# Feed-forward chunks 4 to 7 for both batch rows at once with stationary weights, and two-pass Hadamard products for six of their pieces, in a decoder layer in fp32 precision

**Profiler page.** One profiled execution on the slowest core, in us unless ns is written; L12 is line 12 of the kernel. 1 busy time (PEld: TensorE's weight loads), 2 busy tenths in 40 slices (PEclk: granted clock), 3 DMA queues, 4 the chain that ended last, 5 costly groups with the idle time before them and its releaser, 6 DMA issues.

```text
span 194.6 us, 3603 instructions; the slowest of 8 cores (192.6 to 194.7 us)
## 1 busy us (share of the span) xinstructions
PE 187.9 (97%) x1434; PEld 149.8 (77%) x1434; DVE 139.5 (72%) x258; ACT 99.5 (51%) x184; POOL 26.1 (13%) x48
## 2 busy tenths in 40 slices
PE   8896999999999999999999999999999999999994
PEld 8796877988877788778777677777777777777773
DVE  0754549998974854979497797898787699898202
ACT  3336675887673742385463654456757564714000
POOL 1620000562153200610002100300000000000000
PEclk9999999999999999999999999999999999999999
DMA  5898969999845000850169100600689100000101
GB/s 126 182 235 202 283 167 256 269 267 231 227 145 202 15 0 0 209 226 3 46 226 322 60 0 3 216 2 0 216 291 314 45 0 0 0 3 0 47 0 47
DMA packets 9603, 24.73 MB, mean 127 GB/s; under 512 B 1655, under 2 KB 3159, under 8 KB 9588
## 3 DMA queue, kind: packets, MB, share of 16 engines
q1 hardware_dynamic: 9348, 24.45, 43.9%
q10 hardware_dynamic: 240, 0.07, 0.2%
HBM read 24.06 MB, written 0.46 MB: 126 GB/s over the span
## 4 chain that ended last, share of the span: by engine, by line
PE 86%; DMA 7%; DVE 3%; ACT 2%; SPq 1%; issue 0%; DVEq 0%; ACTq 0%
PE bank L86 20%; PE bank L88 20%; PE bank L87 19%; DMA raw<-in_wk 5%; PE bank L362 4%; PE bank L489 3%; PE bank L445 3%; PE bank L433 3%; PE bank L449 3%; DMA x<-in_x 2%; PE bank L404 2%; PE bank L483 2%; DVE stage L939 2%; PE bank L397 2%; PE bank L412 1%; DVE slot_lo L867 1%
## 5 line engine op out<-in xcount | busy, mean ns | idle before, releaser
L867 DVE TENSOR_TENSOR slot_lo<-raw,slot_hi 128x1024 fp32r<-128x1024 f32 (+1 forms) x40 | 48.9, 1235 | 11.2 <-ACT slot_hi L635 11.1
L635 ACT ACTIVATE slot_hi<-raw 128x1024 fp32r<-128x1024 f32 (+1 forms) x40 | 40.7, 1032 | 8.1 <-DMA raw<-in_wk 4.1
L86 PE MATMUL bank<-slot_hi,xt_hi 128*112 128x512 f32 x88 | 38.4, 437 | 0.2 <-DVE slot_lo L867 0.2
L88 PE MATMUL bank<-slot_hi,xt_lo 128*112 128x512 f32 x88 | 34.7, 394 | 0.0
L87 PE MATMUL bank<-slot_lo,xt_hi 128*112 128x512 f32 x88 | 34.6, 393 | 0.0
L86 PE MATMUL bank<-slot_hi 128*128 128x376 f32 (+1 forms) x56 | 21.3, 380 | 0.1
L87 PE MATMUL bank<-slot_lo,slot_hi 128*128 128x376 f32 (+1 forms) x56 | 20.2, 361 | 0.0
L88 PE MATMUL bank<-slot_hi,slot_lo 128*128 128x376 f32 (+1 forms) x56 | 20.1, 360 | 0.0
L88 PEld LDWEIGHTS bank<-slot_hi,xt_lo 128*112 128x112 f32 x88 | 15.3, 174 | 5.0
L86 PEld LDWEIGHTS bank<-slot_hi,xt_hi 128*112 128x112 f32 x88 | 15.4, 175 | 4.0 <-DVE slot_lo L867 0.4
L87 PEld LDWEIGHTS bank<-slot_lo,xt_hi 128*112 128x112 f32 x88 | 15.5, 176 | 3.2
(11 more groups left out here) (119 smaller groups left out, 321.8 us busy)
## 6 DMA issues: line engine op xcount, KB each, us to landing
raw<-in_f SPq DMA_DIRECT2D x16, 512.0 KB, 7.2
raw<-in_g SPq DMA_DIRECT2D x8, 512.0 KB, 6.1
raw<-in_ctx SPq DMA_DIRECT2D x4, 375.0 KB, 8.3
raw<-in_wq SPq DMA_DIRECT2D x4, 256.0 KB, 5.9
raw<-in_wk SPq DMA_DIRECT2D x2, 512.0 KB, 9.3
raw<-in_wv SPq DMA_DIRECT2D x2, 512.0 KB, 10.7
raw<-in_xk SPq DMA_DIRECT2D x2, 512.0 KB, 6.0
raw<-in_wo SPq DMA_DIRECT2D x8, 128.0 KB, 7.2
```

The costliest lines, as they stand in the source:

```text
L86: pe.matmul(out, w[0], m[0], start=start, stop=False, **kind)
L88: return pe.matmul(out, w[1], m[0], start=False, stop=stop, **kind)
L635: act.activation(hi, src, ACT.Copy).then_inc(s["split_hi"], 1)
L867: dve.tensor_tensor(lo, src, f32(hi), ALU.subtract).then_inc(s["split_lo"], 1)
```

**Old kernel.**

- median of 3 runs: 197.93 us (196.16 to 198.52)
- profiled execution: 196.87 us; span of its slowest core 194.7 us
- spans of the cores: 192.6 to 194.7 us, granted TensorE clock 1.00 on all
- TensorE busy: 187.9 us, 97% of the span
- VectorE busy: 139.5 us, 72%
- ScalarE busy: 99.5 us, 51%
- TensorE on the chain that ended last: 86%
- 155 to 170 us: TensorE, VectorE, ScalarE busy: 15.00, 12.92, 9.38 us of 15.00 us
- 170 to 185 us: the same: 15.00, 10.53, 2.61 us of 15.00 us

**Task.**

```python
x = x + self_attention(_layernorm(x))            # x: 16 x 112 x 512, fp32
x = x + cross_attention(_layernorm(x), ctx_2048, mask)
x = x + ffn(_layernorm(x))

def ffn(x, W1, W2, W3):                          # W1, W3: 2048 x 512; W2: 512 x 2048
    up_gate = jnp.einsum('bsd,hd->bsh', x, W1)
    up_lin = jnp.einsum('bsd,hd->bsh', x, W3)
    hidden = jax.nn.silu(up_gate) * up_lin
    hidden = fwht(hidden)                        # over h = 2048, scaled by 1/sqrt(2048)
    return jnp.einsum('bsh,dh->bsd', hidden, W2)
```

**Patch.** Chunks 4 to 7 are computed for both batch rows at once: 128 hidden units of W1 and of W3 are stationary, and the 224 tokens of the two rows are moving, so that a piece has 24 matmuls of 224 columns and its result already has the hidden units on the partitions, with no transposes. There are still 16 pieces: row 0 chunks 0 to 3, eight pieces of chunks 4 to 7 (two tiles each), row 1 chunks 0 to 3. For pieces 4 to 9 ScalarE and VectorE also split the gated product into hi and lo, and the Hadamard product is two rounded matmuls with a rounded Hadamard matrix; pieces 10 and 11 keep one fp32 matmul. The combining steps for these chunks act on both rows at once. The input of row 1 is transposed one piece earlier, the down weights take the slots of chunks 4 to 7, and the schedule of the splits changes.

The diff, without blank lines and cut to its core:

```diff
@@ -37,31 +37,37 @@
 PIECES = FT // W2T
 UNITS = NB * HQ
 TILES = NB * KT
-TS = 5
-ITEMS = [(j, c) for j, chunks in ((0, range(TS)), (1, range(TS - 1)), (0, range(TS, CHUNKS)), (1, range(TS - 1, CHUNKS))) for c in chunks]
-LEVELS = [(width, j, n) for block in range(2) for j in range(NB)
-          for width, n in ((2, 2 * block), (2, 2 * block + 1), (4, block)) + ((8, 0),) * block]
+HALF = CHUNKS // 2
+WORK = [(0, c, None) for c in range(HALF)] + [(None, c, t) for c in range(HALF, CHUNKS) for t in range(2)] + [(1, c, None) for c in range(HALF)]
+DONE = [(0, c) for c in range(HALF)] + [(None, c) for c in range(HALF, CHUNKS)] + [(1, c) for c in range(HALF)]
+TURNS = [p for p, piece in enumerate(WORK) if piece[2] is None]
+TWO_PASS = range(HALF, HALF + 6)
+LEVELS = [(2, 0, 0), (2, 0, 1), (4, 0, 0), (2, None, 2), (2, None, 3), (4, None, 1), (8, 0, 0), (2, 1, 0), (2, 1, 1), (4, 1, 0), (8, 1, 0)]
...
-        "f6": 5, "f7": 0, "g0": 1, "g1": 3, "g2": 6, "g3": 2}
+        "f6": 5, "f7": 0, "g0": 7, "g1": 4, "g2": 5, "g3": 0}
 SPLITS = list(SLOT)
 SLOTS = 8
 FREE = {"xq": (("k_ready", 2),), "xo": (("q_ready", 2),), "f0": (("v_ready", 2),), "f1": (("ck_ready", 8),), "f2": (("y1_ready", 2),),
         "f3": (("cv_ready", 3),), "f4": (("cq_ready", 2),), "f5": (("cv_ready", 6),), "f6": (("cv_ready", 6),),
-        "f7": (("y2_ready", 2),), "g0": (("rows_ready", TS + 1),), "g1": (("rows_ready", TS + 2),),
-        "g2": (("rows_ready", TS + 3),), "g3": (("rows_ready", TS + 4),)}
+        "f7": (("y2_ready", 2),), "g0": (("rows_ready", HALF + 2),), "g1": (("rows_ready", HALF + 4),),
+        "g2": (("rows_ready", HALF + 6),), "g3": (("rows_ready", HALF + 8),)}
+COMPLETE = {7: 5, 9: 7, 11: 9, 12: 11}
 LATE_HI = {2: (("f5", 0),), 3: (("f5", 1),), 4: (("f6", 0),), 5: (("f6", 1),), 6: (("f7", 0), ("f7", 1)), 7: (("g0", 0),), 8: (("g0", 1),),
-           9: (("g1", 0), ("g1", 1)), 10: (("g2", 0),), 11: (("g2", 1),), 12: (("g3", 0),), 13: (("g3", 1),)}
-LATE_LO = {2: (("f5", 0),), 3: (("f5", 1),), 4: (("f6", 0),), 5: (("f6", 1),), 6: (("f7", 0), ("f7", 1)), 7: (("g0", 0),), 8: (("g0", 1),),
-           9: (("g1", 0),), 11: (("g1", 1), ("g2", 0)), 12: (("g2", 1),)}
+           9: (("g1", 0),), 10: (("g1", 1),), 11: (("g2", 0),), 12: (("g2", 1),), 13: (("g3", 0),), 14: (("g3", 1),)}
+LATE_LO = {3: (("f5", 0), ("f5", 1)), 4: (("f6", 0),), 5: (("f6", 1),), 6: (("f7", 0), ("f7", 1)), 7: (("g0", 0),), 8: (("g0", 1),),
+           9: (("g1", 0),), 10: (("g1", 1),), 11: (("g2", 0),), 12: (("g2", 1),)}
...
@@ -75,6 +81,10 @@
 def level_count(width, j, n):
     return 2 * LEVELS.index((width, j, n)) + 2
+def tokens(j):
+    return slice(0, PT) if j is None else slice(j * T, (j + 1) * T)
...
@@ -173,7 +184,10 @@
         hid = [over("hid_hi", "stage", 2 * FT * PT, [P, FT, PT], F32R), over("hid_lo", "stage", FT * PT, [P, FT, PT], F32R)]
         rows_h = stage[0:T, 10752:10752 + 2 * HC].rearrange("t (i n) -> t i n", n=HC)
         gs = stage[0:T, 11264:11264 + 2 * HC].rearrange("t (b n) -> t b n", b=2)
+        gc = stage[:, 11264:11264 + 2 * HC].rearrange("p (b n) -> p b n", b=2)[:, :, 0:PT]
         ht = stage[:, 11776:11776 + 2 * PT].rearrange("p (b n) -> p b n", b=2)
+        ht2 = [over(f"ht2_{part}", "stage", at, [P, 2, PT], F32R) for part, at in (("hi", 12224), ("lo", 12224 + 2 * PT))]
         bank = [scope.enter_context(nc.psum_tensor(f"bank{n}", [P, 512], F32)) for n in range(8)]
@@ -462,31 +476,59 @@
                                       False, c == KC - 1, skip_group_check=True)
                 last.then_inc(s["y2_ready"], 1)
...
+            def up(p, kcs):
+                j, c, tile = WORK[p]
+                w = chunk(c)
                 if p >= 4:
                     pe.wait_ge(s["rhf_done"], p - 3)
                 split_ready(f"f{c}")
                 for kc in kcs:
-                    last = three_pass(pe, bank[p % 4][0:T, :].rearrange("t (two d) -> t two d", two=2),
-                                      both(xt, slice(None), kc, slice(j * T, (j + 1) * T)), both(chunk(c), slice(None), kc), kc == 0, kc == KC - 1)
+                    if tile is None:
+                        last = three_pass(pe, bank[p % 4][0:T, :].rearrange("t (two d) -> t two d", two=2),
+                                          both(xt, slice(None), kc, tokens(j)), both(w, slice(None), kc), kc == 0, kc == KC - 1)
+                    else:
+                        for two in range(2):
+                            last = three_pass(pe, bank[p % 4][:, two * PT:(two + 1) * PT],
+                                              both(w, slice(None), kc, two, slice(tile * P, (tile + 1) * P)), both(xt, slice(None), kc),
+                                              kc == 0 and two == 0, kc == KC - 1, skip_group_check=True)
                 if kcs[-1] == KC - 1:
                     last.then_inc(s["rows_ready"], 1)
+            def near_read(q):
+                if q >= 2:
+                    pe.wait_ge(s["near_step"], 2 * (q - 1))
             def turn(p):
+                q = DONE.index(WORK[p][0:2])
                 pe.wait_ge(s["rhf_done"], p + 1)
-                if p >= 2:
-                    pe.wait_ge(s["near_step"], 2 * (p - 1))
+                near_read(q)
                 for t in range(2):
-                    last = pe.transpose(bank[4 + p % 2][:, t * T:(t + 1) * T], rows_h[:, p % 2, t * P:(t + 1) * P], ident[0:T, 0:T])
+                    last = pe.transpose(bank[4 + q % 2][:, t * T:(t + 1) * T], rows_h[:, p % 2, t * P:(t + 1) * P], ident[0:T, 0:T])
                 last.then_inc(s["turned"], 1)
             def hadamard(p):
-                pe.wait_ge(s["ht_done"], p + 1)
-                pe.matmul(bank[4 + p % 2][:, PT:2 * PT], had[:], ht[:, p % 2], start=True, stop=True).then_inc(s["hd_ready"], 1)
+                j, c, tile = WORK[p]
+                q = DONE.index((j, c))
+                if tile is None:
+                    pe.wait_ge(s["ht_done"], TURNS.index(p) + 1)
+                else:
+                    if p in TWO_PASS:
+                        pe.wait_ge(s["ht2_lo"], p - HALF + 1)
+                    else:
+                        pe.wait_ge(s["rhf_done"], p + 1)
+                    near_read(q)
+                half = 1 if tile is None else tile
+                if p in TWO_PASS:
+                    out = bank[4 + q % 2][:, half * PT:(half + 1) * PT]
+                    pe.matmul(out, had_r[:], ht2[0][:, p % 2], start=True, stop=False)
+                    pe.matmul(out, had_r[:], ht2[1][:, p % 2], start=False, stop=True).then_inc(s["hd_ready"], 1)
+                    return
+                pe.matmul(bank[4 + q % 2][:, half * PT:(half + 1) * PT], had[:], ht[:, p % 2], start=True, stop=True).then_inc(s["hd_ready"], 1)
...
@@ -598,23 +640,29 @@
             pe.wait_ge(s["cexp_done"], HQ * TILES)
             pe.wait_ge(s["xt_lo_done"], 3)
             pe.wait_ge(s["had_in"], 16)
-            for p in range(len(ITEMS)):
-                if p == TS - 1:
+            pe.wait_ge(s["had_r_done"], 1)
+            for p in range(len(WORK)):
+                if p == HALF:
+                    pe.wait_ge(s["xt_lo_done"], 4)
+                up(p, range(2))
+                if p == 2:
+                    turn(1)
+                    hadamard(0)
+                elif p >= 2 and p - 1 in TURNS:
+                    turn(p - 1)
+                if p - 2 in TWO_PASS:
+                    hadamard(p - 2)
+                if p >= 3 and p - 1 not in TURNS and p - 1 not in TWO_PASS:
+                    hadamard(p - 1)
+                if p == HALF - 1:
                     transpose_x(2, 1, out_bank(1, 1))
-                if p == TS:
-                    pe.wait_ge(s["xt_lo_done"], 4)
-                up_rows(p, range(2))
-                if p >= 2:
-                    turn(p - 1)
-                if p == 2:
-                    hadamard(0)
-                up_rows(p, range(2, KC))
+                up(p, range(2, KC))
                 if p == 1:
                     cross_output(1)
                     turn(0)
-                if p >= 2:
+                if p >= 2 and p - 1 in TURNS:
                     hadamard(p - 1)
-            last = len(ITEMS) - 1
+            last = len(WORK) - 1
             down(0, QUADS[0], bank[6], (0, 1))
             turn(last)
             down(0, QUADS[0], bank[6], (2, 3))
@@ -721,23 +769,35 @@
                 act.activation(xt[0][:, :, j * T:(j + 1) * T], out_bank(j, 1)[:, 0:QT].rearrange("p (c t) -> p c t", c=KC),
                                ACT.Copy).then_inc(s["xt_hi_done"], 1)
-            def rows_gate(p):
+            def gate(p):
+                tile = WORK[p][2]
                 act.wait_ge(s["rows_ready"], p + 1)
                 if p >= 2:
                     act.wait_ge(s["rhf_done"], p - 1)
-                act.activation(gs[:, p % 2], bank[p % 4][0:T, 0:HC], ACT.Silu).then_inc(s["rsilu_done"], 1)
```

(127 more changed lines are left out.)

**After the run.** New time over old: 0.993, so faster.

The changed kernel takes 195.76 us (median of 22 runs, 194.8 to 197.23) against 197.66 us for the kernel before, measured beside it (median of 22 runs). The ratio is 0.993, with a 95% interval of 0.9906 to 0.9953: 0.9 to 1.9 us faster, 1.4 us by the ratio itself, and so within 2%. It is the ratio of the means, 195.85 and 197.25 us, and leaves out one slow execution of the kernel before (214.74 us).

What follows compares the result with a forecast made beforehand. TensorE, never idle from 120 to 185 us, was taken as the bound. Eight pieces falling from 26.9 to 23.8 us save 3.1 us; less 0.5 us of stall, net 2.6 us: 195.3 us, between 193.9 and 197.3.

Steps and rivals of the forecast that it cites:

- The gain on TensorE: In the eight changed up-projection pieces, TensorE work falls from 26.9 to 23.8 us, 3.1 us less.
- The spacing of 0.11 us for 224 columns: In the new pieces, matmuls follow each other 0.11 us apart, weight loads included: 2.67 us a piece, 21.4 us for eight.
- The 0.05 us that the sum allowed each two-pass product for switching: At the six two-pass Hadamard products on TensorE, perhaps 0.05 us of switching on top of 0.22 us.
- What comes back through VectorE: VectorE gets extra subtractions and shorter pieces; TensorE's transposes wait at row 1's first piece, 0.5 us of stall.
- a pile-up at the first piece of row 1: VectorE's combining steps, a split and the gated product there take 5.8 us in a 3.36 us slot.
- little elsewhere: Outside row 1's first piece, TensorE was to stall little; no size was given.
- The strongest way to the other side: VectorE's queue delays gated products of three or four pieces by 1 us each, last splits late: about 199 us.

**Why the kernel became faster, and by about half of what was forecast.**

**The main cause: a TensorE stage that got 2.15 us shorter, less a wait of 0.95 us ahead of it.** With the weights stationary and no transposes, the pieces with two-pass products follow each other every 2.90 us where the old ones took 3.36 us; that is what shortened the stage. On an undisturbed core the twelve and a half pieces from the third transposes to the down projection took 42.40 us before and 40.25 us after, and the stretch just ahead of the first up matmul 12.35 us before and 13.30 us after. Together 1.2 us, within the interval of the timed gain (0.9 to 1.9 us of 197.66 us).

- *The gain on TensorE, forecast at 3.1 us: right.* Eight pieces of 3.36 us were to go from 2.78 to 2.67 us of up-projection matmuls, lose their transposes, and six of them to pay 0.22 us for a two-pass product in place of 0.38 us. With the late waits taken out by rearranging VectorE's work, the stage took 39.15 to 39.27 us, 3.2 us less than the 42.40 us of before. The spacing of 0.11 us for 224 columns, read in the query projection, held in the new pieces. The 0.05 us that the sum allowed each two-pass product for switching did not show: a product that nothing delays took 0.22 us.
- *What comes back through VectorE, forecast at 0.5 us: right for the place that was named, but a second place was missed.* The forecast was a pile-up at the first piece of row 1, 5.8 us of work for a slot of 3.36 us. It is there, and costs 0.6 us at two pairs of transposes (0.65 us from start to start in place of 0.23 us at the first of them). The forecast said "little elsewhere", and 0.5 us were lost elsewhere: the first two-pass product waits for its subtraction, which stands behind six sums and differences and a weight split in VectorE's order. The stage took 40.27 us with both waits and 39.15 us with both taken out: 1.1 us and not 0.5 us.
- *The stretch ahead of the pieces, from the bias matmul of row 0's cross-attention output to the first up matmul: missed.* The sum looked only at the pieces. The change makes ScalarE round the Hadamard matrix right after its table load of 1.28 us, and makes TensorE wait for that ahead of the first piece, 24 us before a product uses it (111.33 and 135.62 us on one core). With this wait moved to the first two-pass product, and nothing else touched, that stretch took 12.33 us again; with this copy and this wait alone put into the kernel before, it took 13.29 us. That is 0.95 us, the largest single part of the missing gain. The wait stood in the diff, and the page before showed TensorE with no slack; what was not done is to ask when ScalarE could be done with the copy.
- *The strongest way to the other side, a kernel at about 199 us through VectorE's queue: did not come.* But a reordering of VectorE did show how it could: with the gated product of row 1's first piece moved ahead of all combining operations, the next pair of transposes started 2.01 us after the matmul ahead in place of 0.23 us, and the stage grew from 40.27 to 41.02 us, although an earlier subtraction had taken the wait at the first two-pass product away in the same run.
- *The two-pass products by themselves* were worth 0.34 us as they stood (stage 40.61 us with all eight in fp32, 40.27 us with six in two passes), of 0.96 us on TensorE; nearly all the rest, 0.56 us, was the wait for their subtractions. Most of the gain is that of the stationary form, without its transposes: with all products in fp32 the stage was already 1.79 us shorter than before.
- The sum of the forecast was 2.6 us: 3.1 less 0.5. The traces give 3.2 less 1.1 less 0.95, 1.2 us. The predicted time, 195.3 us, came close to the median of 195.76 us, partly by luck: the error of the sum is small beside the whole, and the median fell by 1.9 us, where the traces give 1.2 us and the ratio 1.4 us.

Kept as it was in work and form, with the wait moved, the first subtraction ahead of its split, the width-2 step of the last shared chunk behind the gated product, and one split put three pieces later, the kernel had a ratio of 0.9851 (0.9794 to 0.9909) to the kernel before. How much of that the split and how much the order of the width-2 step brings was not separated.

**What to carry to other kernels.**

Cost every new wait in a diff where it is put, not where its data are used: ask when the engine that is waited for can be done, a table load included. When the limiting engine's pieces get shorter, lay the second engine's work along the new, shorter slots, and look for the two or three pieces in which it piles up; its share of busy time, 72% before and after, tells nothing of them. A stretch between two landmarks on the limiting engine, read on several cores, settles 0.3 us where the timed ratio cannot settle 1 us.

**What the runs showed of the hardware that was not expected.**

- The stage repeats to 0.04 us over the eight cores of one execution (0.12 us in the fastest kernel, with the three edits to the wait and to VectorE's order), while the time at which the cores come to the first context-key matmul spreads over 29.55 to 33.75 us in one execution of the changed kernel. Stretches of one core between 15 and 35 us, the slowest and then the fastest one (columns: us, busy time and count of TensorE, weight loads, VectorE, ScalarE and GpSimd, the granted clock, the DMA share, GB/s):

```profile
15.00:35.00 20.00, 17.70 (x123) 14.55 (x122) 10.75 (x13) 11.59 (x17) 0.00 (x0) 0.91 0.99 252
```

```profile
15.00:35.00 20.00, 19.71 (x145) 16.70 (x145) 13.06 (x20) 12.94 (x21) 1.39 (x2) 1.00 1.00 295
```

  On the slow one TensorE stood idle for 2.3 us, and the mean granted clock of the stretch was 0.91, so part of it ran at the lower level. Its DMA rate was 252 GB/s in place of 295, but that alone does not tell: a third core of the same execution moved 250 GB/s with TensorE busy for 19.70 us at a granted clock of 1.00. What sets the spread was not tested. It lies ahead of the changed part and is larger than 1 us, and that is why the medians of two kernels that differ by 1 us need many runs.
- A wait for several semaphores was labelled with the wrong engine in two kernels: "DVE slot_lo", where moving the wait for ScalarE's copy removed it. With that wait moved, the first up matmul started at 112.61 us while the same split ran until 113.40 us. Where the label misled, the two had finished within 0.1 us of each other (110.79 + 0.29 = 111.08 us for the copy and 109.94 + 1.21 = 111.15 us for the split on core 3 of the changed kernel).
